# Second Mamba block: the order of the y transposes on TensorE, a mask scan fed by diagonals of step sizes, and D times x on ScalarE

**Profiler page.** The page is one execution under the profiler, slowest core; times in us unless marked ns, Lnnn a source line. Parts: engine busy times, 40 slices in busy tenths (PEclk is TensorE's granted clock), DMA queues, the critical chain, the costliest instruction groups (busy, mean ns, idle before and its releaser), DMA issues.

```text
span 1558.6 us, 22863 instructions
## 1 busy us (share of the span) xinstructions
PE 1447.0 (93%) x7443; PEld 1074.7 (69%) x7443; DVE 1062.9 (68%) x2487; ACT 726.4 (47%) x1472; POOL 536.1 (34%) x631
## 2 busy tenths in 40 slices
PE   6889999999999999978788998989899999999996
PEld 4557767676767677667355655555578988888895
DVE  7978696858677686831888777878765555645642
ACT  4352524335252625322455555565465554655552
POOL 1444233342424242330123232333235433544343
PEclk9999999999999999988699989999899999999998
DMA  7120202012030302011411111111033333423322
GB/s 239 34 69 15 96 28 93 30 41 81 0 122 0 108 13 82 28 41 41 152 34 38 64 50 57 65 49 54 28 96 76 84 73 97 110 69 70 85 52 27
DMA packets 71846, 100.91 MB, mean 65 GB/s; under 512 B 13000, under 2 KB 58192, under 8 KB 71760
## 3 DMA queue, kind: packets, MB, share of 16 engines
q1 hardware_dynamic: 59472, 82.77, 16.1%
q0 software_dynamic: 12288, 17.05, 6.4%
HBM read 74.30 MB, written 25.49 MB: 64 GB/s over the span
## 4 chain that ended last, share of the span: by engine, by line
PE 62%; issue 16%; DVE 11%; POOL 8%; ACT 2%; DMA 1%; SPq 0%; DVEq 0%; POOLq 0%; ACTq 0%
PE bank L2148 58%; POOL yb L959 2%; DVE u L1513 2%; POOL Xs L951 2%; POOL ry L967 1%; PE bank L2257 1%; PE bank L2526 1%; PE bank L2225 1%; DVE am L1959 1%; POOL out L1017 1%; DVE u L1959 1%; PE bank L2283 1%; PE bank L2354 0%; POOL xg L990 0%; DVE xo L1674 0%
## 5 line engine op out<-in xcount | busy, mean ns | idle before, releaser
L2107 DVE TENSOR_TENSOR aml<-m0big,amh 128x512 fp32r<-128x512 f32 x128 | 88.0, 688 | 176.2 <-ACT amh L1369 176.1
L1017 POOL DMA_INDIRECT out<-EW,IDX x64 | 104.3, 1630 | 220.9 <-DVE EW L2102 206.3
L1364 ACT ACTIVATE m0big<-bank,eb 128x512 f32<-128x512 f32 x128 | 87.9, 687 | 162.9 <-PE bank L2148 147.2
L2148 PE MATMUL bank<-w2h,amh 128*128 128x256 f32 x512 | 147.9, 289 | 0.0
L2148 PE MATMUL bank<-w2h,aml 128*128 128x256 f32 x512 | 144.7, 283 | 0.0
L2148 PE MATMUL bank<-w2l,amh 128*128 128x256 f32 x512 | 144.7, 283 | 0.0
L2148 PE MATMUL bank<-EW,am 128*128 128x256 f32 x512 | 115.8, 379 | 0.0
L1134 ACT ACTIVATE am<-bank,b 128x512 f32<-128x512 f32 x64 | 44.0, 687 | 151.2 <-PE bank L2148 150.6
L2148 PEld LDWEIGHTS bank<-EW,am 128*128 128x128 f32 x512 | 97.2, 190 | 13.5 <-ACT am L1134 0.3
L2148 PEld LDWEIGHTS bank<-w2h,amh 128*128 128x128 f32 x512 | 97.6, 191 | 8.3 <-issue 5.8
L2148 PE MATMUL bank<-xTh,w1h 128*128 128x512 f32 x256 | 102.1, 399 | 0.6 <-DVE xTl L2024 0.6
(11 more groups left out here) (345 smaller groups left out, 3712.5 us busy)
## 6 DMA issues: line engine op xcount, KB each, us to landing
EW<-in_e_w SPq DMA_DIRECT2D x16, 1024.0 KB, 5.6
dA0b<-dA_d SPq DMA_DIRECT2D x16, 512.0 KB, 3.7
E<-dA_d SPq DMA_DIRECT2D x16, 512.0 KB, 5.5
m0big<-dA_d SPq DMA_DIRECT2D x16, 512.0 KB, 4.8
xin<-in_L_attn_x SPq DMA_DIRECT2D x8, 512.0 KB
xp<-in_L_attn_x SPq DMA_DIRECT2D x8, 512.0 KB, 3.7
rows_d<-xo SPq DMA_DIRECT2D x8, 512.0 KB, 3.0
x_d<-xb SPq DMA_DIRECT2D x8, 512.0 KB, 4.1
```

The lines of the kernel that those rows point to most:

```text
L1017: g.indirect_dma_start(out=out_rows, out_offset=bass.IndirectOffsetOnAxis(ap=IDX[:, 4 * u + c:4 * u + c + 1], axis=0), in_=ye[:, q, c, :], ...
L1364: a.activation(am2[:, j % 2, :], bank[j % 2][:, :], ACT.Gelu, bias=eb1[:, u // 2, j:j + 1]).then_inc(gelu_sig.sem, 1)
L2107: v.tensor_tensor(aml[:, j % 4, :], am2[:, j % 2, :], amh[:, j % 4, :], ALU.subtract).then_inc(am_low.sem, 1)
L2148: return t.matmul(out_, lhsT, rhs, start=first, stop=last)
```

**Starting point.**

- median of 3 runs: 1562.1 us (1560.87 to 1565.26)
- profiled execution, its own time: 1560.85 us
- its span in the profile: 1558.6 us
- PE busy: 1447.0 us (93%)
- DVE busy: 1062.9 us (68%)
- ACT busy: 726.4 us (47%)
- POOL busy: 536.1 us (34%)

**Task.**

```python
def step(state, inp):
    dt_t, x_t, B_t, C_t = inp
    dA = jnp.exp(dt_t * A)[:, :, None, None]
    state = state * dA + dt_t[:, :, None, None] * x_t[:, :, :, None] * B_t[:, None, None, :]
    y_t = jnp.einsum('bhpn,bn->bhp', state, C_t) + D_param[None, :, None] * x_t
    return (state, y_t)
...
yg = y * jax.nn.silu(z)
rms = jax.lax.rsqrt(jnp.mean(yg * yg, axis=-1, keepdims=True) + RMS_EPS)
yn = yg * rms * norm_w
return jnp.einsum('ble,de->bld', yn, out_proj_w)
```

**Modification.** TensorE turns y of chunk n-1 ahead of the inter and state products of chunk n, and no longer behind them; ScalarE copies the turned y out (`transposed1`) ahead of reading inter, and the square stays behind it. ScalarE writes a diagonal of dt for each head (`dt_diagonals`, two chunks ahead), which the scan adds in place of the identity, so that the mask holds dt and the intra product takes plain x (`Xsb`). The four ScalarE operations that made x times dt now make D times x (`XD`), which VectorE adds in one operation in place of four.

```diff
-        id4 = tt[:, 0, :]
+        DG = (tt[:, 0, :], tt[:, 1, :])
...
+        s1.xd, s1.dg = counted(s0.xd, CH), sig(n + "dt_diagonals", CH)
...
# ScalarE
-                s1.intra_full.wait_ge(act, i, c - 1)
                 for k in range(NH1):
-                    ins = a.activation(Xdt[:, q, P * k:P * (k + 1)], p[:, P * k:P * (k + 1)], ACT.Copy,
+                    ins = a.activation(XD[:, q, P * k:P * (k + 1)], p[:, P * k:P * (k + 1)], ACT.Copy,
+                                       scale=W[1]["D"][:, k:k + 1])
+                ins.then_inc(s1.xd.sem, 1)
+
+            def dt_diagonals(n):
+                s1.E.wait_ge(act, 0, n - 1)
+                for k in range(NH1):
+                    ins = a.activation(DG[n % 2][:, P * k:P * (k + 1)], ident[:, :], ACT.Copy,
                                        scale=DT[:, NH1 * n + k:NH1 * n + k + 1])
-                ins.then_inc(s1.xdt.sem, 1)
+                ins.then_inc(s1.dg.sem, 1)
...
                              accum_out=ssq[:, c:c + 1]).then_inc(s1.ssq.sem, 1)
+
+            def transposed1(i, c):
                 s1.yo_full.wait_ge(act, i, 2 * c + 1)
                 a.activation(yT[:, :, :], YO2[c % 2][:, :].rearrange("p (k t) -> p k t", k=CH),
...
+            dt_diagonals(0)
+            dt_diagonals(1)
             chunk1(0, 0)
...
                     chunk1(*divmod(n + 1, CH))
+                if n:
+                    transposed1(*divmod(n - 1, CH))
                 inter_read(i, c)
                 if n:
                     square1(*divmod(n - 1, CH))
...
+                if n + 2 < TILES1:
+                    dt_diagonals(n + 2)
             square1(STEPS - 1, CH - 1)
+            transposed1(STEPS - 1, CH - 1)
...
# VectorE
-            v.tensor_copy(id4.rearrange("p (h t) -> p h t", h=NH1),
-                          ident[:, :].unsqueeze(1).to_broadcast([P, NH1, P])).then_inc(prepped, 1)
...
-                v.tensor_tensor_scan(E[:, q, 0:512], dAB[half][:, 512 * q:512 * (q + 1)], id4, 0.0, ALU.mult,
+                s1.dg.wait_ge(dve, 0, n + 1)
+                v.tensor_tensor_scan(E[:, q, 0:512], dAB[half][:, 512 * q:512 * (q + 1)], DG[q], 0.0, ALU.mult,
                                      ALU.add).then_inc(s1.E.sem, 1)
...
-                for k in range(NH1):
-                    sl = slice(P * k, P * (k + 1))
-                    ins = v.scalar_tensor_tensor(out=yb[:, q, sl], in0=Xsb[:, q, sl], scalar=W[1]["D"][:, k:k + 1],
-                                                 in1=yb[:, q, sl], op0=ALU.mult, op1=ALU.add)
-                op(ins)
+                s1.xd.wait_ge(dve, i, c + 1)
+                op(v.tensor_tensor(yb[:, q, :], yb[:, q, :], XD[:, q, :], ALU.add))
...
# TensorE
-                    (s1.zs, s1.xdt)[kind == "state"].wait_ge(pe, 0, min(n + 2, TILES1))
+                    (s1.zs, s1.xd)[kind == "state"].wait_ge(pe, 0, min(n + 2, TILES1))
...
-                s1.xdt.wait_ge(pe, i, c + 1)
+                s1.xsb.wait_ge(pe, i, c + 1)
                 s1.M.wait_ge(pe, i, c + 1)
                 for k in range(NH1):
-                    last = mm(INTRA[:, cols(k)], E[:, q, cols(k)], Xdt[:, q, cols(k)])
+                    last = mm(INTRA[:, cols(k)], E[:, q, cols(k)], Xsb[:, q, cols(k)])
...
-                recur1(i, c)
                 if n:
                     y_turned1(*divmod(n - 1, CH))
+                recur1(i, c)
                 intra1(i, c)
```

More of the change, by code:

```diff
@@ L1845, in _ @@
             s1.sct.wait_ge(dve, 0, 1)
-            dve.wait_ge(prepped, PREPPED + 11)
+            dve.wait_ge(prepped, PREPPED + 10)
             def count(n):
@@ L2403, in open1 @@
                 elif kind in ("z", "xt"):
-                    (s1.zs, s1.xdt)[kind == "xt"].wait_ge(pe, 0, n)
+                    (s1.zs, s1.xd)[kind == "xt"].wait_ge(pe, 0, n)
                 else:
-                    (s1.zs, s1.xdt)[kind == "state"].wait_ge(pe, 0, min(n + 2, TILES1))
+                    (s1.zs, s1.xd)[kind == "state"].wait_ge(pe, 0, min(n + 2, TILES1))
                     if n + 1 == TILES1:
```

**Predicted.** TensorE was taken to set the pace in the L1 Mamba block, losing time in small holes. About 20 us plus most of 7.7 us made 28 us; 1562 - 28 + 7 = 1541 us, range 1525 to 1557.

**Effect.** Run time went down by 1.6%.

The changed kernel took 1537.25 us (median of 4 runs, 1534.23 to 1537.43) against 1561.48 us before (4 runs). The ratio is 0.9842, with a 95% interval from 0.9824 to 0.9861: 24.2 us less.

The account below looks back on a forecast made before the run.

Parts of the forecast that it names:

- The hole before the state product: TensorE's idle time there, 24.4 us over 31 chunks; four transposes of y (0.66 us) fill it, taking about 20 us off.
- the bank: Before the state product TensorE waits for memory shared with the next chunk's turned x, which ScalarE reads until 946.05.
- The projection's wait for the copy of the turned y: TensorE's hole before the projection, 7.7 us in all; most should go because the copy starts earlier, ahead of the square.
- VectorE trades four operations for one, which I don't count: VectorE's four operations of 1.13 us become one; the forecast gave this no gain.
- The 7 us taken off: Allowance against the 28 us gain, for diagonals before the first chunk and holes returning as waits on VectorE or ScalarE.
- open diagonals: Two sets written by ScalarE before the first chunk, with nothing to hide them, about 2.3 us.
- new waits: Some hole comes back as a wait on VectorE or ScalarE in chunks where they are full; no separate size given.
- The way to the other side: Diagonals delay z and readout every chunk, 37 us more, and the projection's wait returns: near 1579 us; slower given 0.11.

**Why the prediction was right in its number and wrong in its sum.**

The forecast was 1541 us, within 1525 to 1557; the kernel took 1537.25 us. Direction and size were right. Of the reasons only a part was.

**Main cause.** TensorE lost time in the L1 block in two ways, by waiting and by running at the lower of its two clocks for part of the block. The change takes 15.5 us of idle time out of the block (40.5 to 25.0 us), and the granted clock rises from 0.92 to 0.97, which takes 12.6 us off the same matmuls (339.8 to 327.2 us). Of the 12.6 us, 4.6 lie in the first chunk, where no y is turned yet. Two other kernels whose TensorE does there just what it does in the kernel before (y turned twice later on, or only TensorE's order changed later on) were as quick in that stretch (12.2 and 12.1 us; the changed kernel 12.3, the kernel before 15.9), so this part isn't shown to be the change's work. The rest takes both halves of the change. The new order alone gave 7.5 us (1554.17 us): it has the same 25.0 us of idle time, but TensorE then runs into VectorE once in most steps, waits 2.15 to 4.08 us there, and its clock falls to 0.90. VectorE's shorter sums (one addition of 0.69 us for four operations that take 1.13 us together) take those waits down; with the four operations put back into the changed kernel it took 1553.1 us. Without the new order the shorter sums are worth little too: 5.9 us, diagonals included (1555.82 us). What ScalarE's part of the new order adds isn't shown: the changed kernel wasn't run without it, and the kernel before with only TensorE's order changed took 1550.33 us, no more than with both.

**The hole before the state product (20 us forecast): right in kind, half in size.** The four transposes of y were to fill this idle time of TensorE, 0.66 us in each of 31 chunks. It fell by 10.5 us, from 24.4 to 13.9. The transposes do fill it: with the order alone the hole was 4.8 us. But the changed kernel's ScalarE writes diagonals where it should start reading the bank, and 0.65 us of the hole came back in a chunk followed in the timeline (z was read 0.80 us after TensorE started to turn x, with the order alone 0.20 us). With the diagonals kept and VectorE's four operations put back the hole was 10.1 us. The forecast put the wait down to the bank and not to GpSimd's Xs, which the state product needs too; that isn't shown. In its own chunk the readout ended at 946.05, and by this line Xs ended at 946.13, with the product at 946.20:

```profile
945.09 1.04 POOL L951 TENSOR_TENSOR Xs<-Xsb,lp 128x512 f32<-128x512 f32 x1 [1.25 <-ACT Xsb L1263]
```

Both follow ScalarE's readout of the turned x, and no run took them apart.

**The projection's wait for the copy of the turned y (7.7 us forecast): right.** It was 8.5 us in the whole block and went to 0.0. That needs ScalarE's new order: with only TensorE's order changed the wait grew to 20.5 us.

**"VectorE trades four operations for one, which I don't count": the step that failed.** The forecast took TensorE as what sets the pace and gave VectorE's shorter list no price, though it expected some waits on VectorE in full chunks. VectorE was 78% busy over the block (296.8 of 380.3 us), but in the crowded part of a step it is full: with the order alone it was busy 22.73 of 24 us ahead of the moment where TensorE stopped for it. The exchange is worth 15.9 us once the order is changed (1553.1 against 1537.25 us). That is about 0.5 us for each of the 32 chunks, close to the 0.44 us between four operations and one, but it doesn't come as 0.44 us a chunk: TensorE's waits for the state update were 15.4 us in six holes with the four operations and 7.9 us with the one addition, and most of the difference is clock. With the four operations TensorE's busy time was 340.9 us, with the one addition 327.2.

**The clock was left out of the sum.** With the kernel before doing the four transposes twice, 124 transposes for nothing in the place of the hole, the clock went from 0.92 to 0.96 and the time from 1561.7 to 1551.7 us. The number came so close by luck: a hole that closed only by half (9.5 us less than forecast) was made up by 12.6 us of clock that the sum doesn't have, 4.6 of them not shown to be the change's. The 7 us taken off were for open diagonals, 2.3 us, which cost 0.3, and for new waits, which came to 5 us (2.6 more for VectorE's state update, 2.3 more for the gated y); the half of the hole that stayed is not in them.

**The way to the other side** (a kernel near 1579 us, if the diagonals hold up every chunk by 1.15 us) didn't come. ScalarE's busy time in the block did rise by 35.8 us, and its price was the part of the hole that stayed. The two sets of diagonals before the first chunk took 2.43 us on ScalarE and held TensorE up by 0.3 us only: from the first turning of x to the second product for z it took 2.82 us, before 2.52.

The Trainium skill, page "TensorE: Matmul & The Clock Gate", section "A second HAM failure mode: psum-queue depth-cycling", tells of a kernel whose TensorE "micro-idles between MM groups frequently enough" that the clock goes up and down. The trace of before agrees: 0.79 us of idle time in nearly every chunk, and ten spells at a granted clock of 0.50 (1.2 of 2.4 GHz) in the block, 0.92 in the mean.

**What to carry to other kernels.**

An engine that is 78% busy on the average, as VectorE was here, can be the bottleneck for part of a step; look for it in windows just ahead of the moment where the paced engine stops, not in the average. Holes of TensorE can cost twice, once as wait and once as clock behind them, so price both, and compare busy times of the same matmuls to see the second. Then compare a stretch that the edit can't reach, to see how much of the clock differs without it (here 3.7 us of 9.4). Two changes that each give little may give much together when each uncovers the other's wait: test the halves, and then the whole with one piece put back.

**What the runs showed of the hardware.**

- Useless work on TensorE can pay through its clock. With 124 transposes more in the holes of the kernel before, the time fell by 10.0 us and the clock of the block was 0.96 instead of 0.92; over the whole program it was 0.972 to 0.975 in every run instead of 0.954 to 0.967.
- The clock doesn't rise equally soon after the same wait. At the start of the block TensorE had stood for 5.42 us in four kernels and then did the same list; the clock stayed at 0.50 for 15 us in two of them (the kernel before, and the one with the new order alone) and for 5 us in the other two (y turned twice, and TensorE's order alone), and the stretch took 15.9 or 12.1 to 12.2 us. Why isn't shown, and each is one execution.
- Less idle time can go with a lower clock. With only TensorE's order changed it was idle for 35.3 us, more than half of it in holes of at most 1.24 us before the projection, and the block's clock was 0.96; with ScalarE's order changed too it was idle for 25.0 us, 18 us of it in six holes of 2.15 to 4.08 us, the clock was 0.90, and the block took 6.8 us longer, 3.8 us of it in the stretch at the start. That the long holes do it is the likely reading, not a tested one. The Trainium skill, page "TensorE: Matmul & The Clock Gate", section "HAM oscillation — how this bites in real kernels", describes waits behind which the clock has to rise anew each time. The trace agrees: after a wait of 2.74 us the next 12 us ran at 0.60, and four transposes took 1.09 us in place of 0.60.
- Long holes aren't needed for a lower clock: with the order of before and the shorter sums no hole in the block was over 1 us, and the clock was 0.92. Which pattern of holes lowers the clock wasn't sorted out further.
